# Attention and composed FFN block on one core: another order of TensorE's work within a batch slot

## The chip, the cores and the metric

The kernel runs on one core of a Trainium2 chip. The metric is the device time of one execution in microseconds. Runs before the change are given with their median.

## The reference

One post-norm transformer block over x of 8 batches x 256 tokens x 128 features, all in float32:

```python
qkv = x @ w_qkv.T + b_qkv                       # 16 heads of 8
scores = q @ k.T / sqrt(8) + mask               # |i - j| <= 8, otherwise -inf
ctx = softmax(scores) @ v
x1 = layernorm(x + ctx @ w_out.T + b_out)
W1 = sum_k w1[k] * fc1_A[k] @ fc1_B[k]          # 32 primitives of rank 64, softmax weights
W2 = sum_k w2[k] * fc2_A[k] @ fc2_B[k]
out = layernorm(x1 + gelu(x1 @ W1) @ W2)        # 128 -> 512 -> 128
```

The two composed matrices don't depend on x: each is a sum over 2048 ranks, done as 16 chunks of 128 ranks, one 128x512 matmul per chunk.

## The kernel before, in words

The work of the eight batches is a software pipeline, written out by hand for each engine. TensorE runs a prologue, then seven slots b = 0 to 6 (L430), then a tail. In slot b it makes the scores of batch b + 1 (L315 to L332), the context of batch b in two halves (`attend`, L334), the projected context of batch b - 1 (`project_out`, L351), the values of batch b + 1 (`values`, L305), the turn of x1 of batch b - 2 (`turn_x1`, L361), the projections q and k of batch b + 3 (`project`), and between them four chunks of the composed weights (`compose`, L370; five in slot 0). Chunks 0 to 15 make the first matrix, chunks 16 to 31 the second. From chunk 14 on, two chunks of every four are rounded: ScalarE and GpSimd split both operands into a high and a low part, and TensorE does three products (L380 to L382) in place of one float32 matmul (L388). Both matrices are summed up in the same PSUM bank, so chunk 16, the first of slot 3, waits until the first matrix has been copied out (`w1h`, ScalarE L587) and its low part made (`w1l`, VectorE L735).

Scores and context use the array in 32-wide tiles (four groups of heads side by side), everything else the whole array.

VectorE's order in slot b (L729): normalise the context of batch b - 1 (L666, L668, L675); in slot 3 also w1l; maximum and subtraction on the first half of the scores of batch b + 1 (L645, L647); the residual sum z of batch b - 1 and its statistics (`add_residual`, L684, L688), which waits for the projected context; maximum and subtraction on the second half; the low part x1l of the turned x1 of batch b - 2 (L698), which waits for ScalarE's copy; the turn of v (L661); the turn of the first half of p (L653); the moments of z (L693); the turn of the second half of p.

ScalarE's order in slot b (L567): q of batch b + 2 placed four times (L515), first half of the exponentials (L534), k placed (L521), the turned x1 copied (L550), one chunk rounded (L542 to L546), second half of the exponentials, the other chunk rounded, and v of batch b + 1 placed (L528).

GpSimd scales the chunks that aren't rounded, makes the low parts, adds biases to x and does the normalising of x1. DMAs for weight chunks are issued by SyncE in a ring of 16; a chunk's transfer waits until the chunk 16 before it has been used.

The waits that matter here: half 0 of the context of batch b needs both turns of p of batch b, v of batch b placed and the context of batch b - 1 normalised. The values of batch b + 1 share a PSUM bank with the projected context and wait for z of batch b - 1. The turn of x1 shares a PSUM bank with q and k and waits until q and k of batch b + 2 are placed. TensorE's waits stand in its queue, and everything behind a wait stays behind it.

Of the kernel before, what the change touches and what calls it, by code (L numbers as in the profile page):

```python
# [13 lines left out]
B, S, D = 8, 256, 128  # L14
# [38 lines left out]
def block_kernel(nc, x, xt, w_qk_t, small, v_masks, late, weights, out):  # L53
# [4 lines left out]
    with ExitStack() as ctx:  # L58
# [230 lines left out]
        def _(pe):  # L289
            done_chunks = [0]  # L290

            def project(b):
                if b == 0:
                    pe.wait_ge(wqk_loaded, 16)
                elif b >= 2:

                    pe.wait_ge(qk_placed, (NQ + 1) * (b if b > 2 else 1))
                pe.wait_ge(xT_loaded[b], 16)
                if b >= 5:
                    pe.wait_ge(x1T_split, b - 4)  # L300
                xb = xT[:, b, HALO:HALO + S]
                pe.matmul(q_ps(b), wqkT[:, 0, :], xb, start=True, stop=True).then_inc(qk_ready, 1)  # L302
                pe.matmul(k_ps(b), wqkT[:, 1, :], xb, start=True, stop=True).then_inc(qk_ready, 1)  # L303

            def values(b):  # L305
                if b == 0:
                    pe.wait_ge(v_masks_loaded, 16)
                    pe.wait_ge(xT_cleared, 2)
                if b >= 1:
                    pe.wait_ge(v_turned, b)  # L310
                if b >= 2:
                    pe.wait_ge(z_added, b - 1)
                pe.matmul(v_ps, wvT, xT[:, b, :], start=True, stop=True).then_inc(v_ready, 1)  # L313

            def scores(b):  # L315
                if b == 0:
                    pe.wait_ge(masks_made, 4)
                    pe.wait_ge(kx_cleared, 1)
                else:
                    pe.wait_ge(shifted, 2 * b)  # L320
                pe.wait_ge(qk_placed, (NQ + 1) * (b + 1))
                for j in range(NQ):
                    r = slice(QB * j, QB * (j + 1))
                    pe.matmul(s_ps[:, j, :], pick_bf[r, :], band_bf[r, :, :], start=True, stop=False,
                              skip_group_check=True)
                for m in range(BLOCKS):
                    for j in range(NQ):
                        r = slice(QB * j, QB * (j + 1))
                        mm = pe.matmul(s_ps[:, j, m * KW:(m + 1) * KW], qx[r, m, :, :], kx[r, m * QB:m * QB + KW],  # L329
                                       start=False, stop=(m == BLOCKS - 1), skip_group_check=True)  # L330
                        if m == BLOCKS - 1 and j % 2 == 1:
                            mm.then_inc(scored, 1)  # L332

            def attend(b, half):  # L334
                if half == 0:
                    pe.wait_ge(p_turned, 2 * (b + 1))
                    pe.wait_ge(v_placed, NQ * (b + 1))
                    if b == 0:
                        pe.wait_ge(vx_ones, 2 * NQ)
                    else:  # L340
                        pe.wait_ge(normalised, b)
                for m in range(half * BLOCKS // 2, (half + 1) * BLOCKS // 2):
                    for j in range(NQ):
                        o = cx_ps[QB * j:QB * (j + 1), m * NQ * (HD + 1):(m + 1) * NQ * (HD + 1)]
                        for w in range(2):
                            mm = pe.matmul(o, pT[:, b % 2, j, m, w, :], vx[:, b % 2, m + w, j, :, :],  # L346
                                           start=(w == 0), stop=(w == 1))
                if half == 1:
                    mm.then_inc(attended, 1)

            def project_out(b):  # L351
                if b > 0:
                    pe.wait_ge(z_added, b)
                pe.wait_ge(v_turned, min(b + 2, B))
                pe.wait_ge(cx_turned, b + 1)
                for t in range(TILES):
                    mm = pe.matmul(y_ps[:, t * D:(t + 1) * D], cT[:, t * GT:(t + 1) * GT, :],  # L357
                                   woutT[:, :], start=True, stop=True)
                mm.then_inc(y_ready, 1)

            def turn_x1(b):  # L361
                if b > 0:
                    pe.wait_ge(x1T_split, b)
                pe.wait_ge(qk_placed, (NQ + 1) * min(b + 5, B))
                pe.wait_ge(x1_made, b + 1)
                for t in range(TILES):
                    mm = pe.transpose(xt_ps[:, t * P:(t + 1) * P], x1[:, b * TILES + t, :], ident[:, :])  # L367
                mm.then_inc(x1_turned, 1)

            def compose(count):  # L370
                for c in range(done_chunks[0], done_chunks[0] + count):
                    start, stop = c % CH == 0, c % CH == CH - 1
                    if c == CH:
                        pe.wait_ge(w1_split, 1)
                    if c in split:
                        k = split.index(c)
                        n = k % HALVES
                        pe.wait_ge(wide_low, k + 1)
                        pe.wait_ge(narrow_low, k + 1)
                        pe.matmul(w_ps, narh[:, n, :], widh[:, n, :], start=start, stop=False, skip_group_check=True)  # L380
                        pe.matmul(w_ps, narh[:, n, :], widl[:, n, :], start=False, stop=False, skip_group_check=True)
                        mm = pe.matmul(w_ps, narl[:, n, :], widh[:, n, :], start=False, stop=stop,  # L382
                                       skip_group_check=True)
                    else:

                        i = c // PAIR
                        pe.wait_ge(nar_scaled, i + 1 - sum(p < i for p in SPLIT_PAIRS))
                        mm = pe.matmul(w_ps, parts[:, c % RING, 0:D], parts[:, c % RING, D:], start=start, stop=stop,  # L388
                                       skip_group_check=True)
                    mm.then_inc(chunk_done, 1)  # L390
                done_chunks[0] += count
# [37 lines left out]

            for b in range(B - 1):  # L430
                scores(b + 1)
                if 1 <= b < B - 3:
                    project_out(b - 1)
                compose(1)
                if b == 0:
                    pe.wait_ge(rowb_made, 1)
                    compose(1)
                elif b >= B - 3:

                    project_out(b - 1)  # L440
                attend(b, 0)
                compose(1)
                if b >= 2:
                    turn_x1(b - 2)
                values(b + 1)
                attend(b, 1)
                compose(2)
                if b + 3 < B:
                    project(b + 3)

            b = B - 1
# [483 lines left out]
```

## Time and profile before

| | |
|---|---|
| median of 2 runs | 116.48 us (115.82 and 117.13) |
| profiled execution, its own time | 116.36 us |
| span in the profile, first to last instruction | 114.5 us |
| busy: TensorE / VectorE / ScalarE / GpSimd | 107.6 / 87.8 / 72.3 / 56.3 us |
| mean granted TensorE clock | 0.989 |

The profile is of one execution. 1.9 us of its time lie outside the span. A matmul of the float32 kind shows as two records, and its modelled end overlaps the next start, so gaps on TensorE are read from starts and from the chain of waits.

### The profile page before, as it was taken

What the parts mean: (1) busy time and instruction counts of PE and PEld (TensorE: products, weight loads), DVE (VectorE), ACT (ScalarE), POOL (GpSimd) and SP (SyncE); (2) the same over time, 40 slices, a digit from 0 to 9 for tenths busy, and PEclk for the clock granted to TensorE, in tenths of its full rate; (3) what the DMA queues carried; (4) which work ended last, traced back from release to release, by engine and by line L of the source; (5) the groups of instructions that cost most, each with busy time, mean ns of one, the idle gap of its engine ahead of it and who ended that gap; (6) DMA issues with size and microseconds to landing.
All of it is one profiled execution on the core that took longest, in us unless ns stands there. A gap on an engine that the chain in (4) does not pass through costs nothing.

```text
span 114.5 us, 4570 instructions
## 1 busy us (share of the span) xinstructions
PE 107.6 (94%) x1929; PEld 79.8 (70%) x1929; DVE 87.8 (77%) x207; ACT 72.3 (63%) x148; POOL 56.3 (49%) x91
## 2 busy tenths in 40 slices
PE   5999999999999999999999999999889999999930
PEld 2567585577567579478668757768668989898920
DVE  4246999958997999998999799999537276637391
ACT  4088758808896899898979789449943180705200
POOL 8212153242579189559839919922552712300960
PEclk9999999999999999999999999999999999999995
DMA  2899988798989878950000000000000000320033
GB/s 63 260 317 350 299 272 277 191 325 238 311 217 305 276 234 271 286 147 9 0 6 0 6 0 6 0 6 0 6 0 6 3 0 13 84 67 24 0 92 92
DMA packets 10676, 14.48 MB, mean 126 GB/s; under 512 B 1057, under 2 KB 6561, under 8 KB 10657
## 3 DMA queue, kind: packets, MB, share of 16 engines
q1 hardware_dynamic: 10368, 13.88, 39.7%
q8 instruction: 15, 0.25, 0.9%
q10 hardware_dynamic: 288, 0.33, 0.8%
q14 instruction: 5, 0.03, 0.1%
HBM read 13.15 MB, written 1.05 MB: 124 GB/s over the span
## 4 chain that ended last, share of the span: by engine, by line
PE 71%; DVE 14%; issue 5%; ACT 4%; POOL 3%; POOLq 1%; ACTq 0%
PE ps L388 15%; PE ps L406 9%; PE ps L329 9%; PE ps L346 8%; DVE pT L653 4%; PE ps L417 4%; PE ps L357 3%; PE ps L400 3%; PE ps L399 3%; PE ps L401 3%; PE ps L302 3%; DVE top L645 2%; PE ps L303 2%; PE ps L367 2%; PE ps L313 2%
## 5 line engine op out<-in xcount | busy, mean ns | idle before, releaser
L388 PE MATMUL ps<-parts 128*128 128x512 f32 x44 | 23.1, 626 | 0.0
L515 ACT ACTIVATE qx<-ps,bqm,small_sb 128x256 f32<-128x256 f32 x32 | 15.5, 563 | 10.5 <-PE ps L329 7.3
L812 POOL TENSOR_TENSOR widl<-parts,widh 128x512 fp32r<-128x512 f32 x10 | 12.9, 1285 | 13.7 <-ACT widh L542 13.7
L653 DVE STREAM_TRANSPOSE pT<-pr 128x1024 f32<-128x1024 f32 x16 | 19.3, 1209 | 0.0
L346 PEld LDWEIGHTS ps<-vx,pT 128*32 128x32 f32 x1024 | 12.2, 111 | 8.3 <-issue 8.1
L645 DVE TENSOR_REDUCE top<-ps 128x16 f32<-128x768 f32 x16 | 15.1, 945 | 3.7 <-PE ps L329 3.7
L534 ACT ACTIVATE pr<-pr 128x768 f32<-128x768 f32 x16 | 13.5, 842 | 4.6 <-DVE pr L647 4.5
L647 DVE TENSOR_TENSOR pr<-ps,top 128x768 f32<-128x768 f32 x16 | 15.3, 957 | 0.6
L329 PEld LDWEIGHTS ps<-kx,qx 32*128 32x128 f32 x512 | 15.4, 187 | 0.0
L329 PE MATMUL ps<-kx,qx 32*128 32x48 f32 x512 | 15.1, 266 | 0.0
L528 ACT ACTIVATE vx<-v_sb 32x288 f32<-32x288 f32 x32 | 14.7, 459 | 0.6
L557 ACT ACTIVATE hT<-ps 128x512 f32<-128x512 f32 x16 | 9.0, 599 | 9.2 <-PE ps L401 7.2
L346 PE MATMUL ps<-vx,pT 128*32 128x36 f32 x1024 | 14.1, 202 | 0.7 <-issue 0.4
L805 POOL TENSOR_TENSOR parts<-parts,wcol 128x256 f32<-128x256 f32 x11 | 6.7, 616 | 11.1 <-DMA parts<-in_weights 8.4
L862 POOL TENSOR_TENSOR rstd<-veps,halfc 128x4 f32<-128x4 f32 (+2 forms) x6 | 5.0, 836 | 13.0 <-DVE veps L702 13.0
L406 PE MATMUL ps<-w,hT 128*128 128x128 f32 x96 | 11.4, 275 | 0.0
L406 PEld LDWEIGHTS ps<-w,hT 128*128 128x128 f32 x96 | 11.1, 192 | 0.1
L388 PEld LDWEIGHTS ps<-parts 128*128 128x128 f32 x44 | 6.9, 189 | 3.2 <-issue 1.9
L550 ACT ACTIVATE x1h<-ps 128x256 fp32r<-128x256 f32 x8 | 3.1, 388 | 7.5 <-PE ps L367 7.5
L821 POOL TENSOR_TENSOR xr<-xr,row_bias 128x256 f32<-128x256 f32 x8 | 5.9, 732 | 3.6 <-DVE row_bias L747 3.6
L399 PE MATMUL ps<-x1h,w1h 128*128 128x512 f32 x16 | 6.7, 421 | 0.0
L400 PE MATMUL ps<-x1l,w1h 128*128 128x512 f32 x16 | 6.3, 396 | 0.0
(92 smaller groups left out, 183.6 us busy)
## 6 DMA issues: line engine op xcount, KB each, us to landing
parts<-in_weights SPq DMA_DIRECT2D x32, 320.0 KB, 4.1
xr<-in_x SPq DMA_DIRECT2D x8, 128.0 KB, 4.2
xT<-in_x_t SPq DMA_DIRECT2D x7, 128.0 KB, 3.6
out<-yo SPq DMA_DIRECT2D x3, 256.0 KB, 2.3
v_masks_sb<-in_v_masks SPq DMA_DIRECT2D x1, 200.0 KB, 3.6
late_sb<-in_late ACTq DMA_DIRECT2D x1, 192.0 KB, 3.5
xT<-in_x_t ACTq DMA_DIRECT2D x1, 128.0 KB, 3.4
wqkT<-in_w_qk_t SPq DMA_DIRECT2D x1, 128.0 KB, 3.2
```

The costliest lines, as they stand in the source:

```text
L329: mm = pe.matmul(s_ps[:, j, m * KW:(m + 1) * KW], qx[r, m, :, :], kx[r, m * QB:m * QB + KW], start=False, stop=(m == BLOCKS - 1), skip_gro ...
L346: mm = pe.matmul(o, pT[:, b % 2, j, m, w, :], vx[:, b % 2, m + w, j, :, :], start=(w == 0), stop=(w == 1))
L388: mm = pe.matmul(w_ps, parts[:, c % RING, 0:D], parts[:, c % RING, D:], start=start, stop=stop, skip_group_check=True)
L399: pe.matmul(h_ps[i], w1h[:, f], x1h[:, tokens], start=True, stop=False)
L406: mm = pe.matmul(ff_ps[:, t * D:(t + 1) * D], hT[:, i, t * P:(t + 1) * P], w2[:, i, :], start=(i == 0 and t == 0), stop=(i == FI - 1), ski ...
L515: act.activation(qx[:, :, u, :], q_ps(b).rearrange("p (m q) -> p m q", q=QB), ACT.Identity, bias=bqm[:, u:u + 1], scale=qm[:, u:u + 1]).th ...
L528: act.activation(vx[r, b % 2, :, :, u, 0:HD], v_sb[r, :, :].rearrange("p m (j d) -> p m j d", j=NQ), ACT.Copy).then_inc(v_placed, 1)
L534: act.activation(p, p, ACT.Exp).then_inc(exp_done, 1)
L645: dve.tensor_reduce(t3, s4, AX.X, ALU.max).then_inc(max_found, 1)
L647: dve.tensor_tensor(pr[:, 2 * n:2 * n + 2, :, 0:KW], s4, t3.unsqueeze(3).broadcast_to([P, 2, BLOCKS, KW]), ALU.subtract).then_inc(shifted, 1)
L653: dve.transpose(pT[:, b % 2, 2 * n:2 * n + 2, :, :, :].rearrange("p c m w q -> p (c m w q)"), pr[:, 2 * n:2 * n + 2, :, :].rearrange("p c ...
L812: pool.tensor_tensor(widl[:, n, :], parts[:, c % RING, D:], widh[:, n, :], ALU.subtract).then_inc(wide_low, 1)
```

## The change

Only TensorE's order within slots 1 to 6 is changed. The projected context of batch b - 1 moves from before the first half of the context (directly after the scores in slots 1 to 4, after the first chunk in slots 5 and 6) to after it. One of the two chunks at the end of the slot moves to directly behind it, so that the chunks stand 1, 2, 1 where they stood 1, 1, 2. The values go ahead of the turn of x1. Slot 0 keeps its order.

```diff
             for b in range(B - 1):
                 scores(b + 1)
-                if 1 <= b < B - 3:
-                    project_out(b - 1)
                 compose(1)
                 if b == 0:
                     pe.wait_ge(rowb_made, 1)
                     compose(1)
-                elif b >= B - 3:
-
+                attend(b, 0)
+                if b >= 1:
                     project_out(b - 1)
-                attend(b, 0)
+                    compose(1)
                 compose(1)
+                values(b + 1)
                 if b >= 2:
                     turn_x1(b - 2)
-                values(b + 1)
                 attend(b, 1)
-                compose(2)
+                compose(1 if b >= 1 else 2)
                 if b + 3 < B:
                     project(b + 3)
```

## Rows read from the trace of the kernel before

**Rows 1.** The page, part 1: busy us, share of the span, instructions.

```profile
PE 107.6 (94%) x1929; PEld 79.8 (70%) x1929; DVE 87.8 (77%) x207; ACT 72.3 (63%) x148; POOL 56.3 (49%) x91
```

**Rows 2.** The chain that ended last, slot 3: start us, us, what.

```profile
43.01 0.27 PE ps L324 x4
...
45.00 0.64 PE ps L357 x4
45.65 0.86 PE ps L388 x2
46.51 0.80 PE ps L346 x49
47.30 1.05 PE ps L388 x2
48.36 0.39 PE ps L367 x2
48.75 0.49 PE ps L313 x2
...
50.47 0.23 PE ps L381
...
52.48 0.28 PE ps L324 x4
```

**Rows 3.** Timeline: start us, us, engine, line; first matmuls of slots 5 and 6.

```profile
61.89 0.34 PE L324 MATMUL ps<-band_bf,pick_bf 32*128 32x384 bf16 x4
...
70.52 0.34 PE L324 MATMUL ps<-band_bf,pick_bf 32*128 32x384 bf16 x4
```

**Rows 4.** Timeline: the turn of x1 in slot 2, then in slot 6.

```profile
38.33 0.46 ACT L521 ACTIVATE kx<-ps,small_sb 128x256 f32<-128x256 f32 x1
38.84 0.20 PEld L367 LDWEIGHTS ps<-late_sb,x 128*128 128x128 f32 x2 [0.76 <-ACT kx L521]
...
74.80 1.12 PE L388 MATMUL ps<-parts 128*128 128x512 f32 x2
...
75.34 0.14 PEld L367 LDWEIGHTS ps<-late_sb,x 128*128 128x128 f32 x1 [0.24 <-issue]
...
75.77 0.38 PE L367 MATMUL ps<-late_sb,x 128*128 128x128 f32 x2
...
76.19 0.38 ACT L550 ACTIVATE x1h<-ps 128x256 fp32r<-128x256 f32 x1 [0.55 <-PE ps L367]
...
76.57 0.87 PE L346 MATMUL ps<-vx,pT 128*32 128x36 f32 x64
```

**Rows 5.** Timeline, VectorE in slot 3: w1l, z, x1l.

```profile
44.46 0.65 DVE L735 TENSOR_TENSOR w1l<-ps,w1h 128x512 fp32r<-128x512 f32 x1
...
46.92 0.42 DVE L684 TENSOR_TENSOR z<-ps,xr 128x256 f32<-128x256 f32 x1
...
49.62 0.41 DVE L698 TENSOR_TENSOR x1l<-ps,x1h 128x256 fp32r<-128x256 f32 x1
```

**Rows 6.** Timeline, slots 5 and 6 up to the context of batch 7.

```profile
67.73 0.38 ACT L550 ACTIVATE x1h<-ps 128x256 fp32r<-128x256 f32 x1 [0.55 <-PE ps L367]
...
68.56 0.41 DVE L698 TENSOR_TENSOR x1l<-ps,x1h 128x256 fp32r<-128x256 f32 x1
...
71.06 1.91 ACT L528 ACTIVATE vx<-v_sb 32x288 f32<-32x288 f32 x4
...
72.85 0.92 DVE L645 TENSOR_REDUCE top<-ps 128x16 f32<-128x768 f32 x1
...
74.68 0.41 DVE L684 TENSOR_TENSOR z<-ps,xr 128x256 f32<-128x256 f32 x1
...
81.42 0.85 PE L346 MATMUL ps<-vx,pT 128*32 128x36 f32 x64 [0.29 <-DVE cx L668]
```

**Rows 7.** Timeline, tail: the projected context of batch 6 and its z.

```profile
82.19 0.71 PE L357 MATMUL ps<-late_sb,cT 128*128 128x128 f32 x4
...
82.94 0.42 DVE L684 TENSOR_TENSOR z<-ps,xr 128x256 f32<-128x256 f32 x1 [1.19 <-PE ps L357]
```

## The prediction

> **What bounds the kernel now.** I read the page's busy times first, then the chain of waits, then the timeline of each slot, engine by engine. Until the last slots TensorE is the bound: it is busy in 94% of the span [rows 1], and in slots 1 to 4 the chain runs through TensorE alone. The pieces of slot 3 show this: it starts at 43.01 and the next slot at 52.48, and the pieces between leave no hole [rows 2]. A reader should see three prices there. The pair of matmuls of one weight chunk takes 0.86 when it follows the projected context and 1.05 when it follows half a context, so leaving the 32-wide tiled form of scores and context costs about 0.2. The projected context, straight after the scores, takes 0.64, of which its own pace (0.43) is also 0.2 less. A product of a rounded chunk goes by at 0.23 each, three to a chunk. Whichever product comes first after scores or half a context pays the 0.2.
>
> Slots 5 and 6 are shorter on TensorE, because no batch is left to project: slot 5 starts at 61.89 and slot 6 at 70.52 [rows 3], 8.6 us. VectorE, without a pause, needs 4.29 from x1l to the next slot's first score operation (68.56 to 72.85), 1.83 from there to z (74.68) [rows 6], and 2.70 from z to x1l (46.92 to 49.62) [rows 5]: 8.8 us per slot. So in slots 2 to 4 VectorE idles for about 0.6 per slot (TensorE's 9.47 against 8.8), and in slots 5 and 6 it falls behind and takes over the chain. Its chain ends where TensorE begins the context of batch 7 at 81.42 [rows 6]. From there to the end the chain is TensorE again, almost without a hole, so what counts for the time is how far 81.42 moves.
>
> **The change, part by part.** No instruction is added or removed. Slot 0 stays as it was. In slots 1 to 6 a slot held three entries into the tiled form and three exits before, and does so after. So the sum of TensorE's own work stays, apart from waits.
>
> *Turn of x1 behind the values.* Before, in slots 2 to 5, the turn waited for ScalarE's placing of the keys: kx begins at 38.33, takes 0.46, and the turn's weight load starts at 38.84, with TensorE already through its chunk. In slot 6, where no keys are placed, the load starts at 75.34, ahead of its matmul at 75.77, and the stretch from the first matmul of the chunk (74.80) to the second half of the context (76.57) takes 1.77 [rows 4]. The same stretch in slot 3 is 1.05 + 0.39 + 0.49 = 1.93 [rows 2]. So each of four slots (2 to 5) pays 0.16 for it. After the change the turn comes 0.86 + 0.69 + 0.49, plus what the projected context adds in front, later in the slot, when the keys are long placed. Gain: 4 x 0.16 = 0.64. Bounds: nothing gained (another delay takes its place) and 4 x 0.4 = 1.6 (the whole turn, as if it were free); I take the row of slot 6, the same operation without a wait.
> The row shows a weight load held back by a wait and one that ran ahead. By the Trainium skill, TensorE: Matmul & The Clock Gate, section "Architectural detail: the array is 16× 32×32, not 1× 128×128", the engine's queue can pull weight loads ahead of running matmuls; if that also worked across a wait, there would have been nothing to gain here and this term would be 0. The load at 38.84 speaks against it.
>
> *Projected context behind the first half of the context.* TensorE's order in a slot is now scores 1.99, chunk 1.05, half a context 0.80 (46.51 to 47.30), projected context 0.64 (it again follows tiled work). It starts at 1.99 + 1.05 + 0.80 = 3.84 after the slot's start on the chain's scale; the timeline's starts lie 0.07 before the chain's. VectorE's residual sum z starts 0.75 after the projected context does (82.19 to 82.94) [rows 7], so at 3.84 - 0.07 + 0.75 = 4.52. Before it started at 46.92 - 43.01 = 3.91 [rows 2, 5], because VectorE came to it only then. So in slots 1 to 4 z starts 0.6 late, with VectorE standing in front of it and the second pair of score operations, the split of x1, the turn of v, both turns of p and the normalising queued behind. VectorE's idle 0.6 covers almost all of that in the steady slots: the scores of the next slot come at the old rhythm, and VectorE is at most 0.1 to 0.3 behind them. TensorE needs z's result only for the values, 0.86 + 0.69 = 1.55 after the projected context, so z's 0.41 is covered. Cost in slots 1, 2 and 4: nothing.
>
> *The turn of x1 comes later, and ScalarE with it.* The turn now starts at 3.84 + 0.64 + 0.86 + 0.69 + 0.49 = 6.52, less 0.07, and ScalarE's copy 0.42 later (75.77 to 76.19) [rows 4], so at 6.87. Behind the copy ScalarE has two rounded chunks, the second exponential and the placing of v. From copy to the end of placing v it takes 71.06 + 1.91 - 67.73 = 5.24 [rows 6], so v is placed at 12.11 after the slot's start. The next slot's half context, earlier than before since no projected context stands ahead, would start at 9.47 - 0.16 + 1.99 + 1.05 - 0.07 = 12.28. That leaves 0.1 to 0.2: no stall in slots 4 and 5, but no cover either. If ScalarE took 0.3 longer anywhere, each such slot would pay it.
>
> *The wait for the split first weight matrix, slot 3.* The first chunk of slot 3 starts the second matrix in the same bank, so it waits until VectorE has made w1l. Before, w1l ran from 44.46 for 0.65, to 45.11, and the projected context covered TensorE up to 45.65, when the chunk began [rows 2, 5]. Now the chunk follows the scores directly: 45.00 - 0.16 = 44.84. And VectorE is later: x1l before was at 49.62 - 43.01 = 6.61. Now it waits for z (+0.61, so 7.22) and for the copied turn, 6.87 + 0.38 + 0.04 = 7.29. Delay 0.68, and w1l ends at 45.11 + 0.68 = 45.79, with 0.06 for the signal 45.85. TensorE stands for 1.0 us, of which the 0.2 for leaving the tiled form can pass during the wait. I take 0.9; bounds 0.3 (w1l not delayed at all: 45.17 - 44.84) and 1.2 (turns of p pushed by another 0.2). This wait isn't made up: TensorE is the bound in slots 3 and 4.
> The rows price an exit from the tiled form at 0.2 wherever one stands. The Trainium skill, TensorEngine Tiling (Array Packing), section "Key Properties", says that changing the tiling mode drains the engine; by that the drain is over before the wait ends and the stall is 0.8, otherwise 1.0.
>
> *Slots 5 and 6.* Slot 5 starts at 61.89 - 3 x 0.16 + 0.9 = 62.31, slot 6 at 70.52 - 0.64 + 0.9 = 70.78. In slot 5 the copy of x1 starts at 62.31 + 6.87 + 0.07 = 69.25 (slot starts of rows 3 are the timeline's, hence + 0.07). So v of batch 6 is placed at 69.25 + 5.24 = 74.49. TensorE reaches that half context at 70.78 + 1.99 + 1.05 = 73.82, because slot 5 has no projection to fill the time, and waits until 74.54: a new stall of 0.7. The projected context starts 0.80 later at 75.34, z at 76.09. VectorE by itself would have been there at 69.25 + 0.42 + 4.29 + 1.83 = 75.79 (x1l, then 68.56 to 72.85 to 74.68), so both push at nearly the same moment. Before, z was at 74.68: a delay of 1.41. From z to the context of batch 7 VectorE worked without a pause, 81.42 - 74.68 = 6.74, and still does. So 81.42 becomes 82.83.
>
> **Sum.** - 0.64 (turns) + 0.9 (w1l) + 1.15 (slot 6: z now 5.31 after the slot's start, before 4.16) = + 1.41. The profiled execution took 116.36 (span 114.5), so 117.8. The median of the runs before is 116.48, 0.12 above the profiled one, which changes nothing. It is + 1.2%, inside the 2% that a measurement of this kernel can about tell from no change.
>
> **Rivals.**
> A. The saving carries through (faster side). If z isn't held up by the projected context and w1l isn't late, VectorE starts slot 5 earlier by the three turns gained, 0.48, and 81.42 becomes 80.9: 115.9. For it: TensorE is the bound in slots 1 to 4 and a gain there is real. Against it: z would have to start before 3.91, while the projected context ends at 4.48. It decides at w1l: done before 44.84 or not. Chance 0.12.
> B. No wait at w1l, but the late slots as I have them: 117.8 - 0.9 = 116.9. For it: the wait hangs on 0.3 to 1.0 us of order in one slot. Against: even undelayed w1l ends after 44.84. Chance 0.14.
> C. The turns gain nothing, because the pair of a full and a rounded chunk, or the values behind them, pay what the turn paid: 117.8 + 0.64 = 118.4. Chance 0.14.
> D. ScalarE becomes the bound in slots 3 to 5: the margin of 0.1 to 0.2 before half a context is eaten up, say by a copy that comes 0.3 later, and TensorE waits about 0.3 in each of slots 4 and 5 and 0.3 more in slot 6: 118.7. For it: ScalarE has nothing idle between the copy and placing v. Chance 0.12.
> My forecast: 0.48.
>
> **How the numbers follow.** The forecast's own spread is 0.6 to either side (0.3 to 1.2 for w1l, 0 to 1.6 for the turns seldom together). Rival A reaches 115.9, D 118.7 and with its own spread 119.2. The range 116.1 to 119.0 leaves out part of A and of D. Slower by over 2% means above 118.8: a tenth of the forecast, a quarter of C, half of D, together 0.15. Faster by over 2% means below 114.2, which no case reaches; 0.03 for what I don't see. Same: 0.82.
>
> **What would show it.** Right: the weight load of the turn of x1 ahead of its matmul in slots 2 to 5; z about 0.6 later in slots 1 to 4, with VectorE idle in front of it and released by the projected context; TensorE idle for most of a microsecond in front of the first chunk of slot 3, released by w1l; TensorE idle for about 0.7 in front of the context of batch 6, released by the placing of v; the context of batch 7 near 82.8. Wrong: slots 2 to 4 all longer than 9.5 (then ScalarE or VectorE is the bound), no idle time at w1l, or the context of batch 7 before 81.4.

## The result, and the profile after

| | before | after |
|---|---|---|
| median, us | 116.13 (10 runs, 115.46 to 118.17) | 118.67 (11 runs, 117.27 to 119.6) |
| ratio | | 1.0156, 95% interval 1.0105 to 1.0207 |
| profiled execution, its own time | 116.36 | 117.76 |
| span | 114.5 | 116.0 |
| from the first matmul of slot 1 to the context of batch 7 | 57.34 | 58.97 |

The changed kernel is slower, by 1.6%; the interval reaches 2.1%, so whether it is slower by over 2% stays open. The ratio leaves disturbed executions out; the medians of the table don't. The last row of the table is the better yardstick inside a profile: slot 1 starts anywhere between 23.66 and 24.71 in the executions profiled here, with the loads of the prologue, and that has nothing to do with the order of the slots. By it the change costs 1.63 us, where the forecast's sum was 1.41.

The page after, TensorE's chunk matmuls (part 5: busy us, mean ns, then idle time before them and what ended most of it):

```profile
L388 PE MATMUL ps<-parts 128*128 128x512 f32 x44 | 23.1, 621 | 1.3 <-DVE w1l L733 0.9
```

Before, this group had no idle time. Of the 1.3 us idle after, 0.9 were ended by w1l; this is what the reader sees first. Now the timeline after, in the order of time (start us, us, engine, line, operation; in brackets the engine's idle time before it and what ended it). Slots 2 and 3, which answer to [rows 4, 5]:

```profile
38.51 0.42 DVE L682 TENSOR_TENSOR z<-ps,xr 128x256 f32<-128x256 f32 x1 [0.54 <-PE ps L357]
...
40.12 0.38 PEld L367 LDWEIGHTS ps<-late_sb,x 128*128 128x128 f32 x2
...
40.35 0.38 PE L367 MATMUL ps<-late_sb,x 128*128 128x128 f32 x2
...
43.23 0.34 PE L324 MATMUL ps<-band_bf,pick_bf 32*128 32x384 bf16 x4
...
45.52 0.65 DVE L733 TENSOR_TENSOR w1l<-ps,w1h 128x512 fp32r<-128x512 f32 x1
...
46.22 1.13 PE L388 MATMUL ps<-parts 128*128 128x512 f32 x2 [0.94 <-DVE w1l L733]
47.28 0.87 PE L346 MATMUL ps<-vx,pT 128*32 128x36 f32 x64
...
53.54 0.34 PE L324 MATMUL ps<-band_bf,pick_bf 32*128 32x384 bf16 x4
```

z now waits 0.54 for the projected context; the weights of the turn of x1 load at 40.12, ahead of their matmul at 40.35, where before they stood behind the wait for the keys; and TensorE stands 0.94 before the first chunk of slot 3. Slot 3 takes 53.54 - 43.23 = 10.31, where it was 9.46. Slots 5 and 6, which answer to [rows 3, 6]:

```profile
62.84 0.34 PE L324 MATMUL ps<-band_bf,pick_bf 32*128 32x384 bf16 x4
...
69.69 0.38 ACT L548 ACTIVATE x1h<-ps 128x256 fp32r<-128x256 f32 x1 [1.00 <-PE ps L367]
...
70.14 0.41 DVE L696 TENSOR_TENSOR x1l<-ps,x1h 128x256 fp32r<-128x256 f32 x1
...
71.29 0.34 PE L324 MATMUL ps<-band_bf,pick_bf 32*128 32x384 bf16 x4
...
73.02 1.91 ACT L526 ACTIVATE vx<-v_sb 32x288 f32<-32x288 f32 x4
...
75.03 1.01 PE L346 MATMUL ps<-vx,pT 128*32 128x36 f32 x64 [0.63 <-ACT vx L526]
...
76.72 0.42 DVE L682 TENSOR_TENSOR z<-ps,xr 128x256 f32<-128x256 f32 x1 [0.38 <-PE ps L357]
...
83.48 0.85 PE L346 MATMUL ps<-vx,pT 128*32 128x36 f32 x64 [0.75 <-DVE cx L666]
```

v of batch 6 is placed at 73.02 + 1.91 = 74.93, TensorE waits 0.63 for it, z comes at 76.72, 5.43 after the start of slot 6 (before 4.16), and the context of batch 7 follows 6.76 behind z, as before (6.74). The chain between 69.69 and 75.03 is now ScalarE's.

### The profile page after: what moved, and what is told of

It is laid out like the page before. It is cut to its first block, busy times and chain, and to the rows that moved or that the text cites. A ratio compares the mean times of both kernels' runs of the same rounds, so it can differ in the third digit from the quotient of the medians.

```text
span 116.0 us, 4570 instructions
## 1 busy us (share of the span) xinstructions
PE 107.3 (93%) x1929; PEld 80.5 (69%) x1929; DVE 88.2 (76%) x207; ACT 72.2 (62%) x148; POOL 56.3 (49%) x91
## 3 DMA queue, kind: packets, MB, share of 16 engines
q1 hardware_dynamic: 10368, 13.88, 38.8%
HBM read 13.15 MB, written 1.05 MB: 122 GB/s over the span
## 4 chain that ended last, share of the span: by engine, by line
PE 66%; DVE 14%; DMA 9%; ACT 4%; issue 2%; POOL 1%; POOLq 1%
PE ps L388 14%; PE ps L406 9%; PE ps L346 9%; PE ps L329 7%; DMA parts<-in_weights 7%; PE ps L357 4%; DVE pT L651 4%; DMA xT<-in_x_t 3%; PE ps L399 3%; PE ps L400 3%; PE ps L401 3%; PE ps L313 2%; PE ps L303 2%; PE ps L302 2%; PE ps L412 2%
## 5 line engine op out<-in xcount | busy, mean ns | idle before, releaser
L682 DVE TENSOR_TENSOR z<-ps,xr 128x256 f32<-128x256 f32 x8 | 3.4, 425 | 4.8 <-PE ps L357 4.8
```

## The experiments

All ratios are to the kernel before, on the same chip. "The path" is short for the distance from the first matmul of slot 1 to the context of batch 7 in the profile: 57.34 before, 58.97 after.

**1. Slot 3 with its old cover.**

```diff
                 scores(b + 1)
+                if b == 3:
+                    project_out(b - 1)
                 compose(1)
...
                 if b >= 1:
-                    project_out(b - 1)
+                    if b != 3:
+                        project_out(b - 1)
                     compose(1)
```

> The changed kernel, but in slot 3 alone the projected context stands straight after the scores again, ahead of the first chunk. Theory (three terms: turns -0.64, the wait for w1l +0.9, slot 6 +1.15): TensorE's idle time before the chunk of slot 3 (0.94 in the profile after) goes, slot 3 takes 9.3 to 9.4 from its first matmul to that of slot 4 in place of 10.3, and the whole is 0.8 to 0.9 us shorter than the changed kernel: ratio to the kernel before about 1.007. The stall before the context of batch 6 stays at 0.6. Rival (the wait for w1l only takes the place of another wait, for ScalarE's placing of v or for VectorE, which stand just behind it): slot 3 keeps 10.0 or more, the idle time shows before the context of batch 3, and the ratio stays at 1.015.

Measured: ratio 1.0067 (1.0034 to 1.0100), path 58.53. The ratio is the one expected; slot 3 is not. It takes 9.87, and TensorE now waits in front of the projected context:

```profile
45.32 0.68 PE L357 MATMUL ps<-late_sb,cT 128*128 128x128 f32 x4 [0.46 <-DVE cT L676]
```

VectorE comes out of slot 2 late, so whatever needs it straight behind the scores waits: w1l or the normalised context. Half of the stall stays. The ratio fell further than the path (0.44) did. About half of the difference is the low clock of experiment 9, which the changed kernel has in some executions and this one in none of 10 (1.0131 without it, in place of 1.0156); the rest is within the intervals.

**2. The values ahead of the turn of x1 alone**, run twice (e2_swap_alone, e13_swap_again). This is the kernel before with one line moved:

```diff
+                values(b + 1)
                 if b >= 2:
                     turn_x1(b - 2)
-                values(b + 1)
```

> The kernel before with the values ahead of the turn of x1 and nothing else. Theory: the turn no longer waits for the placing of the keys, so slots 2 to 5 are 0.15 to 0.2 shorter each; VectorE isn't later, since its split of x1 starts 0.1 after the copy is there; the context of batch 7 comes 0.48 earlier counted from the start of slot 1; ratio 0.995. Rival (the saving is lost at VectorE, or the values pay what the turn paid): slots 2 to 4 stay at 9.45, ratio 1.000.

> The kernel before with the values ahead of the turn of x1 and nothing else, once more with more executions. Theory: 0.55 us less than before (three slots of 0.16 to 0.19 in front of the context of batch 7), ratio 0.993 to 0.996, interval below 1, no execution with a mean clock of 0.98 or less. Rival: the first result was chance, ratio 0.998 or more.

Measured: ratio 0.9941 (0.9907 to 0.9975), path 56.97; again 0.9945 (0.9916 to 0.9974), path 56.86. In the first, slots 3, 4 and 5 take 9.29, 9.30 and 8.43, where they took 9.46, 9.48 and 8.63. Slot 2 gains nothing there (9.45): the second half of its context takes 0.95 from its start to the next product's, where 0.80 is usual, with no wait that the profile shows. In the repetition slots 2 to 5 take 9.30, 9.33, 9.29 and 8.44. The timeline of the first in slot 3:

```profile
48.06 0.48 ACT L521 ACTIVATE kx<-ps,small_sb 128x256 f32<-128x256 f32 x1
...
48.61 0.32 PEld L367 LDWEIGHTS ps<-late_sb,x 128*128 128x128 f32 x2
48.79 0.38 PE L367 MATMUL ps<-late_sb,x 128*128 128x128 f32 x2
```

The keys are placed at 48.54, and the weights load while the values still stream. The saving is real. This kernel is faster than both, by 0.6% against the kernel before, with intervals that leave out 1.

**3. The change without that swap.**

```diff
-                values(b + 1)
                 if b >= 2:
                     turn_x1(b - 2)
+                values(b + 1)
```

> The changed kernel with the turn of x1 ahead of the values, as in the kernel before. Theory: the move of the projected context alone already puts the turn behind the placing of the keys, so nothing is lost in slots 2 to 4 (9.3 each, slot 3 10.2 to 10.3); the copy comes 0.5 earlier, v is placed earlier, and the stall of TensorE before the context of batch 6 shrinks from 0.63 to 0.1 to 0.2. But VectorE comes to z hardly earlier, so the whole gains at most 0.3: ratio 1.013. Rival (ScalarE alone sets slot 6): 0.5 us shorter than the changed kernel, ratio 1.011 or less, and z of slot 6 at 4.9 after the slot's start in place of 5.4.

Measured: ratio 1.0097 (1.0062 to 1.0131), path 58.50, 0.47 shorter than after. Half context 0 of batch 6 starts 3.27 after its slot (70.86), 0.22 later than without a wait and 0.10 behind the placing of v, so the wait shrank as expected. z of slot 6 now follows VectorE alone:

```profile
69.73 0.41 DVE L696 TENSOR_TENSOR x1l<-ps,x1h 128x256 fp32r<-128x256 f32 x1
...
70.86 0.34 PE L324 MATMUL ps<-band_bf,pick_bf 32*128 32x384 bf16 x4
...
74.13 0.92 PE L346 MATMUL ps<-vx,pT 128*32 128x36 f32 x64
...
75.85 0.41 DVE L682 TENSOR_TENSOR z<-ps,xr 128x256 f32<-128x256 f32 x1
```

From x1l to z it takes 6.12 here, VectorE's own work without a pause, and 76.72 - 70.14 = 6.58 after the change. So ScalarE's late placing of v costs 0.46 in slot 6, and my limit of 0.3 for it was too low. The rival, z at 4.9 after the slot's start, came closer (4.99). So with the projected context moved, the swap only hurts: the turn is behind the keys anyway, and slots 4 and 5 take 9.30 and 8.44 here too. What the swap gains alone and what the other moves cost alone (0.97%) therefore don't add up to the whole. (The idle time at w1l is 0.58 here, because the second half context of slot 2 took 1.23 in place of 0.87; slots 2 and 3 together take 19.62, as after.)

**4. The old places in slot 2 alone.** In this and the next kernels a tuple says which slots have the projected context and the chunks in the old places; the values stay ahead of the turn.

```diff
+                old = b in (2,)
                 scores(b + 1)
+                if old and 1 <= b < B - 3:
+                    project_out(b - 1)
                 compose(1)
                 if b == 0:
                     pe.wait_ge(rowb_made, 1)
                     compose(1)
+                elif old and b >= B - 3:
+                    project_out(b - 1)
                 attend(b, 0)
-                if b >= 1:
+                if b >= 1 and not old:
                     project_out(b - 1)
                     compose(1)
...
-                compose(1 if b >= 1 else 2)
+                compose(1 if b >= 1 and not old else 2)
```

> The changed kernel, but slot 2 has the old places of the projected context and of the chunks (the values stay ahead of the turn). Slot 3 keeps the new order, so its first chunk still follows the scores. Theory (the wait for w1l is mostly VectorE's delay carried over from slot 2): w1l ends 0.6 to 0.7 earlier against the start of slot 3, TensorE's idle time before the chunk falls from 0.94 to 0.2 to 0.3, ratio 1.008. Rival (it is the lost cover of the projected context that counts): idle time stays at 0.6 or more, ratio 1.012 or more.

Measured: ratio 1.0076 (1.0041 to 1.0111), path 58.33. VectorE and TensorE in slot 3, which starts at 43.09 here:

```profile
44.46 0.65 DVE L738 TENSOR_TENSOR w1l<-ps,w1h 128x512 fp32r<-128x512 f32 x1
...
45.17 1.12 PE L388 MATMUL ps<-parts 128*128 128x512 f32 x2
```

The chunk begins 2.08 after the slot's start, 0.09 later than without a wait, though it still has no cover. Slot 3 takes 9.39. But 0.09 is less than this order leaves: the second half context of slot 2 took 1.02 to the next product in place of 0.80, which gave VectorE 0.22 more. Experiment 7 has the same order in slots 2 and 3, without that delay, and TensorE waits 0.26 at w1l; slots 2 and 3 together take the same in both (18.99 and 18.98, after 19.62). So of the stall of 0.94 about 0.65 is a delay that VectorE carries over from slot 2, and about 0.3 is left by the missing cover alone. That is what the expectation said (0.2 to 0.3).

**5. The new places in slot 3 alone** (the tuple is (0, 1, 2, 4, 5, 6)).

> The kernel with the values ahead of the turn, in the old order otherwise, and the new places of the projected context and of the chunks in slot 3 alone. Theory (the wait for w1l needs both: no cover, and a VectorE late from slot 2): here w1l isn't late, so TensorE is idle before the chunk of slot 3 for 0.2 at most, slot 3 takes 9.3 to 9.5, VectorE's wait at z of slot 3 is swallowed by its idle time, and the ratio stays that of the swap alone, 0.994 to 0.996. Rival (the missing cover is enough): idle 0.6 or more in slot 3, ratio 1.000 or more.

Measured: ratio 1.0003 (0.9978 to 1.0028), path 57.71. This expectation failed, and the theory with it in one point. TensorE waits 0.31 at w1l, and then again in slot 4:

```profile
45.37 1.13 PE L388 MATMUL ps<-parts 128*128 128x512 f32 x2 [0.31 <-DVE w1l L738]
...
55.20 0.68 PE L357 MATMUL ps<-late_sb,cT 128*128 128x128 f32 x4 [0.45 <-DVE cT L678]
```

A z delayed by 0.6 is swallowed by VectorE's idle time only where the next slot asks for nothing of VectorE right behind its scores. In the old order the projected context stands there, in slot 3 of the new order w1l does. That also explains experiment 1. Against the swap alone (paths 56.97 and 56.86) one slot in the new order costs 0.74 to 0.85. With experiments 1 and 4 all four cases of slot 3 are measured: VectorE on time and the cover in place, no wait; on time without the cover, 0.3; late with the cover, 0.46; late without it, 0.94.

**6. The old places in slots 5 and 6.** The tuple is (5, 6).

> The changed kernel with the old places of the projected context and of the chunks in slots 5 and 6 (the values stay ahead of the turn). Theory (of the loss, 1.15 was said to arise in slots 5 and 6, where VectorE falls behind and ScalarE's placing of v comes late for a slot without a projection): TensorE's idle 0.63 before the context of batch 6 goes, VectorE doesn't wait at z of slots 5 and 6 (0.39 and 0.38 after the change), and z of slot 6 comes 0.8 to 0.9 earlier against the start of slot 5. Ratio 1.008. Rival (slots 5 and 6 only pass on what was lost in slot 3): no more than 0.2 us shorter than the changed kernel, ratio 1.014.

Measured: ratio 1.0064 (1.0038 to 1.0090). The path is 59.43, but this execution ran at the low clock of experiment 9 in slot 3, which takes 11.64. Slots 5 and 6 lie behind that stretch:

```profile
63.89 0.34 PE L324 MATMUL ps<-band_bf,pick_bf 32*128 32x384 bf16 x4
...
76.84 0.42 DVE L687 TENSOR_TENSOR z<-ps,xr 128x256 f32<-128x256 f32 x1
```

From the start of slot 5 to z of slot 6 it is 12.95, and 76.72 - 62.84 = 13.88 after: 0.93 less. The half context of batch 6 starts without a wait. The theory holds.

**7. Slots 2, 5 and 6 in the old places.**

> The changed kernel with the old places of the projected context and of the chunks in slots 2, 5 and 6, so the new places stand in slots 1, 3 and 4 alone. Theory (the wait for w1l and the loss in slots 5 and 6 are two terms that add): against the changed kernel 0.8 goes in slot 3 and 0.9 in slots 5 and 6, ratio 1.000 to 1.002. Rival (what is taken away at one place comes back at the next, as the projected context waited 0.46 in slot 3 when it alone stood in the old place): ratio 1.005 or more.

Measured: ratio 1.0015 (0.9978 to 1.0051), path 57.37. TensorE in slot 3:

```profile
45.79 1.12 PE L388 MATMUL ps<-parts 128*128 128x512 f32 x2 [0.26 <-DVE w1l L738]
```

The two terms add: the path is 1.60 shorter than after, where experiments 4 and 6 give 0.64 and 0.93. What is left of the new order in slots 1, 3 and 4 just uses up what the swap gains.

**8. ScalarE, twice.** In the first kernel only slot 5 differs from the change; in the second only TensorE's order does.

```diff
+                if b == 5:
+                    place_v(b + 1)
                 for k in halves[1:]:
                     round_chunk(k)
...
-                if b >= 0:
+                if b >= 0 and b != 5:
                     place_v(b + 1)
```

> The changed kernel; ScalarE in slot 5 places v ahead of the second rounded chunk (it otherwise comes behind it), so v of batch 6 is placed 1.1 us earlier. Theory (both ScalarE and VectorE push slot 6, VectorE 0.38 behind): TensorE's idle 0.63 before the context of batch 6 goes, but z of slot 6 comes only 0.3 to 0.4 earlier, as VectorE isn't there before. Ratio 1.012. Rival (ScalarE alone): 0.6 us or more shorter, ratio 1.010 or less.

Measured: ratio 1.0220 (1.0155 to 1.0285, 4 executions), where 1.012 was expected. The wait before the context of batch 6 is gone (it starts 3.04 after its slot, without idle time), but z of slot 6 is later than ever, and not for TensorE:

```profile
78.44 0.42 DVE L684 TENSOR_TENSOR z<-ps,xr 128x256 f32<-128x256 f32 x1 [1.52 <-POOL x L832]
```

The chunk rounded later came to GpSimd later, and GpSimd splits it before it centres x1, for which z has to wait. The experiment says nothing about the share of ScalarE; experiment 3 does.

```diff
                 values(b + 1)
+                attend(b, 1)
                 if b >= 2:
                     turn_x1(b - 2)
-                attend(b, 1)
```

> The changed kernel with the turn of x1 behind the second half of the context, so ScalarE's copy and with it the placing of v come 0.8 to 1.0 later in each slot. Theory (the margin of v placed before half a context is 0.1 to 0.3 after the change): TensorE now waits for the placing of v in slots 4 and 5 too, 0.6 to 0.9 each, and 0.9 more in slot 6; slots 3 and 4 take 10.0 or more where the rest of slot 4 was 9.3; ratio 1.035 to 1.045. Rival (ScalarE has room to spare in the slots with a projection): slot 4 stays at 9.3, ratio 1.025 or less.

Measured: ratio 1.0569 (1.0502 to 1.0636), path 63.13. Slots 3 and 4 take 11.23 and 10.07. In slots 4 and 6:

```profile
56.03 1.91 ACT L526 ACTIVATE vx<-v_sb 32x288 f32<-32x288 f32 x4
...
58.04 0.85 PE L346 MATMUL ps<-vx,pT 128*32 128x36 f32 x64 [0.20 <-issue]
...
78.17 0.86 PE L346 MATMUL ps<-vx,pT 128*32 128x36 f32 x64 [1.62 <-ACT vx L526]
```

In slot 4 the half context starts 0.10 behind the end of the placing of v (57.94), so the margin is used up there, as in slot 5. But the wait is 0.20 in each of them, where 0.6 to 0.9 was expected, and 1.62 in slot 6, where it was 0.63 and 0.9 more was expected. The whole loss is larger than expected, since w1l is later too (1.34 of idle time there) and the projections of slots 2 to 4 wait 0.33 each for x1l.

**9. The clock behind the stall.** The executions of the changed kernel fall into two groups, of 117.3 to 117.9 us with a mean granted clock of 0.988 to 1.0 and of 118.7 to 119.6 with one of 0.974 to 0.976 (5 of 12; one of 118.71 at 0.998 fits neither). The changed kernel again, and with the stall filled:

```diff
                 scores(b + 1)
+                if b == 3:
+                    pe.wait_ge(v_turned, b + 1)
+                    for n in range(4):
+                        pe.matmul(ps[:, 5, :], warm_in[:, 0:P], warm_in[:, :], start=True, stop=True)
                 compose(1)
```

> The changed kernel once more, beside the other kernels of this call on one chip. Theory: 3 to 6 in 10 executions with a mean clock of 0.974 to 0.980 that take 118.6 or more, the others 117.3 to 117.9; ratio about 1.016. Rival (the executions with the low clock were the chip's): none of them here, ratio 1.012.

> The changed kernel with four bf16 matmuls of zeros (128x512, into a bank that is free there) ahead of the first chunk of slot 3; nothing reads what they make. Theory (a second price of the idle time at w1l: in 5 of 12 executions of the changed kernel the mean granted clock was 0.974 to 0.976, and those took 118.7 to 119.6 against 117.3 to 117.9 otherwise): the four matmuls fill most of the idle 0.94, slot 3 still takes 10.3, but no execution has a mean clock below 0.985, none takes more than 118.5, and the ratio is 1.011 to 1.014. Rival (the low clock has nothing to do with this idle time): about 4 in 10 executions still show 0.974 to 0.986, ratio 1.016 or more.

Measured: again, ratio 1.0186 (1.0126 to 1.0247), 3 of 6 executions with a mean clock of 0.974 to 0.985, which took 118.5 to 119.2. Filled: ratio 1.0131 (1.0089 to 1.0173), all 6 executions between 117.2 and 117.9 at 0.992 or more, path 58.97, the same to the hundredth as after. In its slot 3 (start 42.87) the four matmuls fill the gap and the chunk still begins 2.99 behind the slot's start, as after:

```profile
44.86 1.04 PE L435 MATMUL ps<-warm_in 128*128 128x512 bf16 x4
45.86 1.12 PE L388 MATMUL ps<-parts 128*128 128x512 f32 x2
46.92 0.87 PE L346 MATMUL ps<-vx,pT 128*32 128x36 f32 x64
```

The profile of the repeated kernel caught a low one. Busy us and count per engine in stretches, then the granted clock (PEclk), DMA share and GB/s:

```profile
44.00:46.00 2.00, 1.06 (x25) 0.78 (x22) 1.95 (x4) 1.90 (x6) 1.92 (x5) 1.00 0.78 253
46.00:48.00 2.00, 2.00 (x67) 1.17 (x65) 1.32 (x2) 2.00 (x5) 1.86 (x4) 0.60 0.97 291
48.00:50.00 2.00, 2.00 (x7) 1.48 (x7) 0.79 (x3) 0.86 (x2) 0.22 (x1) 0.55 0.41 152
50.00:52.00 2.00, 2.00 (x37) 1.31 (x38) 1.94 (x3) 0.17 (x1) 0.00 (x0) 1.00 0.63 178
```

and its TensorE behind the stall:

```profile
45.55 1.27 PE L388 MATMUL ps<-parts 128*128 128x512 f32 x2 [0.94 <-DVE w1l L733]
46.75 1.23 PE L346 MATMUL ps<-vx,pT 128*32 128x36 f32 x64
47.91 1.22 PE L357 MATMUL ps<-late_sb,cT 128*128 128x128 f32 x4
48.93 1.47 PE L388 MATMUL ps<-parts 128*128 128x512 f32 x2
```

Within a microsecond of the idle 0.94 the clock goes to its lower level, 1.2 GHz (0.60 and 0.55 as means of two stretches, 0.50 from 48 to 50 in the profile of experiment 6, and the same place in the first kernel of experiment 8), and the half context takes 1.23 where it took 0.87. Slot 3 takes 11.74 in place of 10.31 and the path 60.32, 1.35 more. With the stall filled nothing of that is seen; with 8 of 18 executions of the changed kernel at the low clock, six clean ones in a row would come by luck about once in 30. Of the kernels tried, those that stand 0.58 or more at w1l (experiments 3, 6 and 8) had such executions too, 9 of 25; those with 0.46 or less at one place in slot 3 (experiments 1, 2, 4, 5 and 7), none of 62. The length of a stall doesn't decide by itself: experiments 1 and 4 keep the stall of 0.63 in slot 6 and 0.75 in front of the context of batch 7, and none of their 20 executions has the low clock. The kernel before had one at 0.983 among 68, whose cause wasn't seen. The Trainium skill, TensorE: Matmul & The Clock Gate, section "What's actually happening", describes the lower clock as the default state, which activity lifts; the clock falling behind a stall and the filler's effect agree with that.

## Why the prediction was right, point by point

- **TensorE's own work unchanged, three exits from the tiled form before and after.** Right: slot 1, which has no turn of x1, takes 9.41 before and after, and slots 2 and 4 take 9.31 and 9.30, the 9.47 less the 0.16 of the turn.
- **The turns, 4 x 0.16 = 0.64.** Right in size (slots 2, 4 and 5 are 0.15, 0.18 and 0.18 shorter), and experiment 2 shows it alone. The working gave it to the wrong move: once the projected context is moved the turn is behind the keys without the swap, and the swap then costs 0.46 in slot 6 (experiment 3).
- **z at 4.52 instead of 3.91, covered in slots 1, 2 and 4.** It came 4.59 after the timeline's slot start (38.51 - 33.92), which is 4.52 from the chain's, as forecast. "Nothing" was right in slots 1, 2 and 4 of this kernel only. Experiments 1 and 5 show the cover to be narrower than I put it: VectorE's lateness reappears as 0.45 wherever its product is needed behind the scores.
- **The wait for w1l, 0.9.** Idle 0.94; slot 3 is 0.85 longer net of the 0.16 gained, so the term is 1.0. The 0.2 for leaving the tiled form didn't pass during the wait: the chunk begins 2.99 behind the slot's start, 1.00 later than without a wait, and still takes 1.06 to the half context (46.22 to 47.28), as it does behind the scores without a wait (1.05 in slot 2). With whole-array matmuls in the gap it takes 1.06 too (45.86 to 46.92), so behind a wait this 0.2 isn't the tiled form's; a weight load held back by the wait, as at the turn of x1, would explain it. Of the sizes weighed, 0.8 and 1.0, the second came. Its cause is mostly the delay carried over from slot 2 (about 0.65) and for the rest the lost cover, the 0.3 of the lower bound (experiments 4, 5 and 7).
- **Slots 5 and 6, 1.15.** The wait for the placing of v was 0.63 (forecast 0.7), z 5.43 after its slot (forecast 5.31), the term 1.27. Of it 0.46 is ScalarE's and the other 0.81 VectorE's; I had put them 0.3 apart.
- **The sum.** + 1.63 on the path for + 1.41. That the profiled times differ by 1.40, nearly the forecast's sum, is partly luck: slot 1 started 0.43 later after, the tail from the context of batch 7 on was 0.56 shorter, and 0.10 less lay outside the span. Of the 0.56, 0.43 is idle time in the midst of the second half context of batch 7 in the tail of before:

```profile
84.23 0.67 PE L346 MATMUL ps<-vx,pT 128*32 128x36 f32 x41
85.34 0.46 PE L346 MATMUL ps<-vx,pT 128*32 128x36 f32 x23 [0.43 <-issue]
```

- **What was missing.** No term and no rival had the clock. In about two of five executions the stall at w1l cost another 1.35 us. The ratio 1.0156 and the gap between the medians contain that; the stalls alone give 1.013 (experiment 9, filled). The range held it, but for a reason that I hadn't seen. The chance of 0.15 for slower by over 2% would have been higher with it.
- **Rivals.** A fell with w1l at 46.17, 0.95 behind the chunk's turn (43.23 + 1.99). B fell with the same wait, C with slots 2, 4 and 5. D was near: half a context began 0.27 and 0.26 behind the placing of v in slots 4 and 5, and experiment 8 shows what it costs when that is used up.

## What to carry to other kernels

When a short step is moved behind a longer one, look at who waits for its result and what is queued behind that waiting instruction, and follow the delay into the next slot: here the moved step's consumer lost 0.6, and the price was paid one slot later, at the one place where the bound engine needs the late one at once. Split a reordering into its single moves and time each. Here one line of it alone gains 0.55%, the rest alone loses 1%, and together they lose 1.6%, because the line repeats a gain that the rest already has, and makes ScalarE late in slot 6. When a stall of TensorE can't be avoided, look at the granted clock behind it in several executions; if it falls there, as it did here in about two of five, the stall has a second price, and filling it is worth a try.

## What the runs showed of the hardware that was not expected

- An idle 0.94 us of TensorE, in a stretch otherwise at the full granted clock, was followed by between 3 and 4 us at 1.2 GHz in some executions and not in others of the same kernel (5 of 12 and 3 of 6). Why one execution has it and another not stays open; four bf16 matmuls of zeros in the gap kept it away in 6 of 6. Idle times of 0.63 and 0.75 in slot 6 and behind it had nothing of the kind after them in the 20 executions of experiments 1 and 4.
- The first chunk behind a wait takes 1.06 to the next product whether tiled work or whole-array matmuls stand ahead of the wait, where a chunk that follows the projected context without one takes 0.96 on the same scale (45.48 to 46.44 before).
- A run of 64 small matmuls sometimes takes 0.1 to 0.4 longer than its usual 0.87, with no wait of the kernel inside it. The place differs from kernel to kernel: the tail of before (0.43), slot 2 of experiments 2, 3 and 4 (0.15, 0.36 and 0.22). It sets how finely two profiles can be compared by their spans.
